# Softmax normalization two blocks later, and a second PSUM bank for the transposes of P

## The edit

In both attentions the reciprocal (Ln, Exp) and the scaling of a block move from the block's own step to the start of the flush of that block, two steps later. The list of pending blocks now carries the count of the exponential instead of that of the scaling. The transposes of a flush go to `ps_pt` or to `ps_b`, by `(ti // 4) % 2` in the causal and `par % 2` in the local attention, each with a guard of its own; the other users of `ps_b` wait for that guard too. The causal part is shown; in the local part the same is done for two heads at once, and the columns of `statc` are laid out 8 to a buffer instead of 4.

```diff
                 def flush_pt(prev):
-                    ti, par, norm_v = prev
+                    ti, par, sum_c = prev
+                    pr.op("scalar", "activation", statc[:, 8 * par + 7:8 * par + 8],
+                          statc[:, 8 * par + 5:8 * par + 6], AF.Ln,
+                          wait=[(Cc, sum_c)], inc=[Cc])
+                    pr.op("scalar", "activation", statc[:, 8 * par + 6:8 * par + 7],
+                          statc[:, 8 * par + 7:8 * par + 8], AF.Exp,
+                          scale=negone[:, :], inc=[Cc])
+                    rc_c = Cc.at()
+                    slen = 128 * (ti + 1)
+                    pr.op("vector", "tensor_scalar",
+                          paO[:, 2048 * par:2048 * par + slen],
+                          paO[:, 2048 * par:2048 * par + slen],
+                          statc[:, 8 * par + 6:8 * par + 7], None, ALU.mult,
+                          wait=[rc_c], inc=[V])
+                    norm_v = V.n
                     sub = ti % 4
+                    gpar = (ti // 4) % 2
+                    bank = ps_pt if gpar == 0 else ps_b
                     for j0 in range(0, ti + 1, 4):
                         jn = min(4, ti + 1 - j0)
                         for j in range(j0, j0 + jn):
                             pr.op("tensor", "matmul",
-                                  ps_pt[:, 128 * (j - j0):128 * (j - j0 + 1)],
+                                  bank[:, 128 * (j - j0):128 * (j - j0 + 1)],
                                   paO[:, 2048 * par + 128 * j:2048 * par + 128 * (j + 1)],
                                   idn[:, :], start=True, stop=True,
-                                  wait=[(V.sem, norm_v)] + gw("ps_pt"), inc=[Tc])
+                                  wait=[(V.sem, norm_v)] + gw(("pt", gpar)) +
+                                       (gw("ps_b") if gpar == 1 else []), inc=[Tc])
                         pr.op("vector", "tensor_copy",
...
-                        guard["ps_pt"] = (V, V.n)
+                        guard[("pt", gpar)] = (V, V.n)
...
                     guard[("st", par)] = (Cc, Cc.n)
-                    pr.op("scalar", "activation", statc[:, 8 * par + 7:8 * par + 8],
-                          statc[:, 8 * par + 5:8 * par + 6], AF.Ln, inc=[Cc])
-                    pr.op("scalar", "activation", statc[:, 8 * par + 6:8 * par + 7],
-                          statc[:, 8 * par + 7:8 * par + 8], AF.Exp,
-                          scale=negone[:, :], inc=[Cc])
-                    rc_c = Cc.at()
-                    pr.op("vector", "tensor_scalar",
-                          paO[:, 2048 * par:2048 * par + slen],
-                          paO[:, 2048 * par:2048 * par + slen],
-                          statc[:, 8 * par + 6:8 * par + 7], None, ALU.mult,
-                          wait=[rc_c] + ([pt_state[par]] if par in pt_state else []),
-                          inc=[V])
-                    pending.append((ti, par, V.n))
+                    pending.append((ti, par, Cc.n))
                     if len(pending) > 2:
                         p_ = pending.pop(0)
                         flush_pt(p_)
```

More of the change, by code:

```diff
@@ L653, in build_program @@
                           qlatT[:, 512 * n:512 * (n + 1)], start=True, stop=True,
-                          wait=[ckv_v, w_l] + gw("ps_b"), inc=[Tc])
+                          wait=[ckv_v, w_l] + gw("ps_b") + gw(("pt", 1)), inc=[Tc])
                     pr.op("vector", "tensor_copy", qlT[:, 512 * n:512 * (n + 1)],
@@ L669, in flush_pt @@
                             pr.op("tensor", "matmul",
-                                  ps_pt[:, 128 * (j - j0):128 * (j - j0 + 1)],
+                                  bank[:, 128 * (j - j0):128 * (j - j0 + 1)],
                                   paO[:, 2048 * par + 128 * j:2048 * par + 128 * (j + 1)],
                                   idn[:, :], start=True, stop=True,
-                                  wait=[(V.sem, norm_v)] + gw("ps_pt"), inc=[Tc])
+                                  wait=[(V.sem, norm_v)] + gw(("pt", gpar)) +
+                                       (gw("ps_b") if gpar == 1 else []), inc=[Tc])
                         pr.op("vector", "tensor_copy",
                               ptGv[:, j0:j0 + jn, 128 * sub:128 * (sub + 1)],
-                              ps_pt[:, 0:128 * jn].rearrange("p (j s) -> p j s", s=128),
+                              bank[:, 0:128 * jn].rearrange("p (j s) -> p j s", s=128),
                               wait=[Tc.at()], inc=[V])
-                        guard["ps_pt"] = (V, V.n)
+                        guard[("pt", gpar)] = (V, V.n)
                     pt_state[par] = (Tc, Tc.n)
@@ L899, in build_program @@
                                       ssrow[:, 512 * n:512 * (n + 1)], start=True,
-                                      stop=True, wait=[V.at()] + gw("ps_b"), inc=[Tc])
+                                      stop=True,
+                                      wait=[V.at()] + gw("ps_b") + gw(("pt", 1)),
+                                      inc=[Tc])
                                 sc = i64[:, :] if side == 0 else onecol_f[:, :]
@@ L940, in flush_prev @@
                     def flush_prev(prev):
-                        cc, w, qi, klo, klen, par, diag_v = prev
+                        cc, w, qi, klo, klen, par, sum_c = prev
+                        pr.op("scalar", "activation",
+                              statc[:, 8 * par + 4:8 * par + 6],
+                              statc[:, 8 * par + 6:8 * par + 8], AF.Ln,
+                              wait=[(Cc, sum_c)], inc=[Cc])
+                        pr.op("scalar", "activation",
+                              statc[:, 8 * par + 4:8 * par + 6],
+                              statc[:, 8 * par + 4:8 * par + 6], AF.Exp,
+                              scale=negone[:, :], inc=[Cc])
+                        rc_c = Cc.at()
+                        for hh in range(2):
+                            pr.op("vector", "tensor_scalar",
+                                  pa4[:, (2 * par + hh) * 1024:
+                                      (2 * par + hh) * 1024 + klen],
+                                  pa4[:, (2 * par + hh) * 1024:
+                                      (2 * par + hh) * 1024 + klen],
+                                  statc[:, 8 * par + 4 + hh:8 * par + 5 + hh],
+                                  None, ALU.mult, wait=[rc_c], inc=[V])
+                        norm_v = V.n
                         nk = klen // 128
+                        gpar = par % 2
+                        bank = ps_pt if gpar == 0 else ps_b
                         for hh in range(2):
@@ L951, in flush_prev @@
                                           idn[:, :], start=True, stop=True,
-                                          wait=[(V.sem, diag_v)] + gw("ps_pt"),
+                                          wait=[(V.sem, norm_v)] + gw(("pt", gpar)) +
+                                               (gw("ps_b") if gpar == 1 else []),
                                           inc=[Tc])
@@ L956, in flush_prev @@
                                           1024 * hh + 128 * (j0 + jn)],
-                                      ps_pt[:, 0:128 * jn], wait=[Tc.at()], inc=[V])
-                                guard["ps_pt"] = (V, V.n)
+                                      bank[:, 0:128 * jn], wait=[Tc.at()], inc=[V])
+                                guard[("pt", gpar)] = (V, V.n)
                         pt_c = V.at()
@@ L1020, in build_program @@
                                     pr.op("vector", "tensor_reduce",
-                                          statc[:, 4 * par + hh:4 * par + hh + 1],
+                                          statc[:, 8 * par + hh:8 * par + hh + 1],
                                           ps_sc[:, 1024 * hh:1024 * hh + klen],
@@ L1031, in build_program @@
                                           AF.Exp,
-                                          bias=statc[:, 4 * par + hh:4 * par + hh + 1],
+                                          bias=statc[:, 8 * par + hh:8 * par + hh + 1],
                                           scale=onecol_f[:, :],
-                                          accum_out=statc[:, 4 * par + 2 + hh:
-                                                          4 * par + 3 + hh],
+                                          accum_out=statc[:, 8 * par + 6 + hh:
+                                                          8 * par + 7 + hh],
                                           wait=[mask_v] + ([pt_state[par]]
@@ L1040, in build_program @@
                                 guard[("st", par)] = (Cc, Cc.n)
[L1041 to L1061, removed]
+                                pending.append((cc, w, qi, klo, klen, par, Cc.n))
                                 if len(pending) > 2:
```

## The computation

```python
# x: (16, 2048, 1024); layer norm and modulation around both parts left out
# 1. latent attention, 16 heads, causal, latent width 128
scores = einsum('bhtl,bsl->bhts', ql, c_kv) / sqrt(64)
scores = where(tril(ones((T, T))), scores, -inf)
attn = softmax(scores, axis=-1)
ctx = einsum('bhts,bsl->bhtl', attn, c_kv)
...
# 2. two layers of: local attention (8 heads of width 64, window 512,
#    one window back), then a gated MLP of width 2730
sim = einsum('bhwid,bhwjd->bhwij', bq, bk)
sim = where(mask, -finfo.max, sim)          # i < j, or i > j + 512
attn = softmax(sim, axis=-1)
out = einsum('bhwij,bhwjd->bhwid', attn, bv)
x = x + out @ wo
x = x + (a * gelu(g)) @ w2 + b2             # a, g from layernorm(shift(x)) @ w1 + b1
```

## The kernel as it stood

| | before |
|---|---|
| time, median of 2 runs | 14859.57 us (14728.07 to 14991.07) |
| the profiled execution's own time | 14790.56 us |
| its span on the slowest core | 14789.0 us |
| granted TensorE clock, mean of that core | 0.619 |
| TensorE matmul busy | 6112.5 us (41%) |
| VectorE busy | 5467.8 us (37%) |
| ScalarE busy | 2314.6 us (16%) |

### One profiled run, no edit

How to read it: one execution, slowest core, us unless ns; L and a number is a source line. 1 busy time by engine, 2 the same in 40 slices (tenths; PEclk the granted TensorE clock), 3 DMA queues, 4 the chain that set the end, 5 groups by cost and what they waited for, 6 DMA issues and landing times. The chain is left out here.

```text
span 14789.0 us, 79130 instructions; the slowest of 8 cores (14698.3 to 14789.0 us)
## 1 busy us (share of the span) xinstructions
PE 6112.5 (41%) x25581; PEld 2454.9 (17%) x25936; DVE 5467.8 (37%) x8300; ACT 2314.6 (16%) x4832; POOL 321.8 (2%) x608
## 2 busy tenths in 40 slices
PE   3333333242345742336623333333233565333455
PEld 0111111011112210112201111110011122111122
DVE  3544444444332135331234444443633221543221
ACT  0122222102210001210112222220122100022110
POOL 0000000000000000000000000000000000000000
PEclk6555555565558865559855555556555787555688
DMA  3000000100002210003220000001000122000123
GB/s 108 0 0 0 0 0 0 49 6 0 0 13 40 50 26 0 0 3 50 41 76 0 0 0 0 0 0 54 0 0 3 27 38 58 3 0 0 20 39 84
DMA packets 118241, 293.89 MB, mean 20 GB/s; under 512 B 34754, under 2 KB 47298, under 8 KB 104386
## 3 DMA queue, kind: packets, MB, share of 16 engines
q0 software_dynamic: 86864, 162.67, 6.9%
q1 hardware_dynamic: 30964, 126.15, 2.5%
HBM read 414.65 MB, written 35.18 MB: 30 GB/s over the span
## 5 line engine op out<-in xcount | busy, mean ns | idle before, releaser
L115 DVE TENSOR_REDUCE s_statc<-ps_sc 128x1 f32<-128x512 f32 (+4 forms) x1792 | 1162.1, 649 | 1179.7 <-PE ps_pt L115 767.2
L115 PE MATMUL ps_pt<-s_idn,paO_b 128*128 128x128 bf16 x4352 | 691.4, 303 | 2161.7 <-DVE ptG_b L115 2161.7
L115 DVE CAST ptG_b<-ps_pt 128x512 bf16<-128x512 f32 (+3 forms) x1280 | 782.9, 612 | 600.2 <-PE ps_pt L115 580.7
L115 ACT ACTIVATE paO_b<-ps_sc,s_statc,s_onecol_f 128x128 bf16<-128x128 f32 (+15 forms) x512 | 643.6, 1257 | 2151.1 <-DVE s_statc L115 2151.0
L115 PEld LDWEIGHTS ps_pt<-s_idn,paO_b 128*128 128x128 bf16 x4352 | 399.0, 131 | 2462.5 <-DVE ptG_b L115 2424.7
L115 DVE TENSOR_SCALAR paO_b<-paO_b,s_statc 128x128 bf16<-128x128 bf16 (+15 forms) x512 | 257.7, 503 | 1106.7 <-ACT s_statc L115 1106.7
L115 PE MATMUL ps_sc<-ckvT_b,qlT_b 128*128 128x512 bf16 (+3 forms) x1228 | 514.1, 536 | 330.6 <-ACT paO_b L115 286.5
L115 PE MATMUL ps_a<-nn_b1L,w1s_b1L 128*128 128x512 bf16 x1380 | 360.5, 405 | 467.2 <-DVE h1b_b1L L115 304.9
L115 PE MATMUL ps_a<-nn_b0L,w1s_b0L 128*128 128x512 bf16 x1380 | 357.3, 402 | 467.7 <-DVE h1b_b0L L115 305.1
L115 PE MATMUL ps_pt<-s_idn,pa_b0L 128*128 128x128 bf16 x1120 | 203.7, 306 | 800.9 <-DVE pt_b0L L115 800.9
L115 PE MATMUL ps_pt<-s_idn,pa_b1L 128*128 128x128 bf16 x1120 | 203.8, 306 | 800.0 <-DVE pt_b1L L115 800.0
(11 more groups left out here) (234 smaller groups left out, 8820.6 us busy)
## 6 DMA issues: line engine op xcount, KB each, us to landing
u_wms<-wmodh SPq DMA_DIRECT2D x8, 3072.0 KB, 12.8
w1s_b0L<-w1a POOLq DMA_DIRECT2D x88, 256.0 KB, 4.0
w1s_b0L<-w1g POOLq DMA_DIRECT2D x88, 256.0 KB, 4.8
w2s_b0L<-w2b POOLq DMA_DIRECT2D x32, 704.0 KB, 6.3
w1s_b1L<-w1a POOLq DMA_DIRECT2D x88, 256.0 KB, 3.9
w1s_b1L<-w1g POOLq DMA_DIRECT2D x88, 256.0 KB, 4.9
w2s_b1L<-w2b POOLq DMA_DIRECT2D x32, 704.0 KB, 6.3
s_xb<-xT SPq DMA_DIRECT2D x16, 1024.0 KB, 14.8
```

The costliest lines, as they stand in the source:

```text
L115: fn = lambda e, m=method, a=args, k=kwargs: getattr(e, m)(*a, **k)
```

## A guess before measuring

Each step of both attentions was taken as one serial chain. Causal +330 and local +175, less 30 given back, made net +475 us on the profiled 14,790; it named 15,280 us, range 15,090 to 15,470.

## Measured

The kernel now needs 3.4% more time.

| | before | after |
|---|---|---|
| time, median | 14847.29 us (14718.58 to 15213.89, 10 runs) | 15244.3 us (15212.81 to 15363.31, 11 runs) |
| ratio of after to before | | 1.0337, 95% interval 1.0292 to 1.0382 |
| profiled execution, its own time | 14790.56 us | 15323.39 us |
| causal attention, both batch elements (core 6 before, core 2 after) | 4501.8 us | 4797.4 us |
| local attention, all four times (the same cores) | 2847.6 us | 3036.6 us |

The change made the kernel slower by 3.4%, by the ratio. In some executions the cores of one die ran longer at a lower granted clock (15016.1 us at 0.606 against 14701.9 us at 0.624 in one execution of the kernel before), which raises a median; the ratios and their intervals leave such executions out.

What follows compares the result with a forecast made beforehand.

Steps and rivals of the forecast that it cites:

- The wait for ScalarE stays on the path: Both attentions: Ln and Exp, issued behind the new block's exponential on in-order ScalarE, keep the 2.16 us mean wait (1106.7 us).
- The second bank hides nothing, since it alternates by block, or by four: Transposes in both attentions: copies within a block keep sharing one bank, so their waits stay; no gain.
- The strongest counter-case: Second bank hides copies' waits, 580.7 us causal and twice 187.4 local; about 14,310 us; faster by over 2%: chance 0.04.
- Causal first copies: Causal attention: first copy of older block waits a round trip, 448 x 0.77 = 345 us, say 330 for small blocks.
- Given back: First two steps of each head lose their ScalarE wait, at most 138 us; next scores still wait, so perhaps 30.
- Local first copies: Local attention: first copies wait a round trip in 256 steps at 0.58 to 0.77 us, 148 to 197, say 175 us.

## Afterwards

### Why the prediction was right

The forecast was 15,280 us (15,090 to 15,470); the median of the changed kernel was 15,244 us, the ratio to the kernel before 1.0337. The mechanism was the forecast one; the nearness of the totals is in part luck, as the sum below shows.

**The main cause.** The flush of a block now begins with its scaling, and its first transposes need that scaling. Before, they had run while VectorE was still reducing the newer block, so the first copy of a flush followed the scaling 0.04 us later; now it waits 0.77 us for four transposes. Over the span the causal copies' waits grew from 580.7 to 909.1 us, the local ones by 87.3 us per batch element, together most of the 484.6 us by which the two attentions grew. With the scaling moved one step ahead of its flush, and all else as changed, the kernel took 14799.63 us (ratio to before 0.9954), and with the scaling back in its own step 14864.8 us (1.0036): without the round trip the loss is gone.

**"The wait for ScalarE stays on the path."** Right. VectorE waited 2.16 us on average for the reciprocal before (1106.7 over 512) and 2.27 us after (1018.0 over 448; the short waits of each head's first two steps are the ones that went). The Ln of a block whose row sum had been ready for two steps started 0.03 us after the end of the new block's exponential and the read of its sum. With Ln and Exp issued behind their own exponential, and only the scaling deferred, the wait vanished and the kernel took 13800.62 us, ratio 0.931. So the same two-step delay is worth 7% or costs 3%, by the place of two 0.2 to 0.3 us instructions in ScalarE's order. The Trainium skill (PSUM — Partial Sum Buffer, section Engine vs sequencer instructions) states that the queues of ScalarE and VectorE are strictly first in, first out; the trace agrees, since the old block's Ln started at 2647.38 us, behind the exponential that had begun at 2645.62 us. It does not test the queue alone: the kernel itself makes each ScalarE operation wait for the one before it.

**"The second bank hides nothing, since it alternates by block, or by four."** Right. With all transposes in one bank the attentions took 7833.5 us, with two 7834.0 us. Inside a block the second group of transposes still waits 0.85 us for the copy of the first. The strongest counter-case, that the bank would take away the copies' 955.5 us of waits (580.7 and twice 187.4), did not come about in any part.

**The sum, term by term.** VectorE's idle time in the stages of the two cores compared, sorted by the operation that it stood before, accounts for the difference.

- *Causal first copies, +330 us expected* (14 of 16 steps in each of 32 heads at 0.77 us, less for small blocks). The idle time before the copies grew by 310.0 us, 599.7 to 909.7. This counts the gaps of 0.04 us that first copies had before and that the sums of waits, with their 328.4 us more, leave out. The 0.77 us holds for a full group of four transposes; a group of one to three costs 0.45 to 0.67 us.
- *Given back, 30 us expected* (the first two steps of each head have no scaling any more, but the next scores still wait for the exponential). The reason was right and nothing was left of the gain: the idle time before the scaling fell by 90.0 us, that before the maxima grew by 89.9. In the second and third step of the heads it went from 2.3 to 93.9 us. The causal stages grew by 295.6 us, 14.3 less than the copies' idle time, by smaller waits that no term named; that the 30 us came near was luck.
- *Local first copies, +175 us expected.* The waits grew by 174.6 us (twice 87.3), the idle time with its small gaps by 167.1. The stages grew by 189.0 us: the idle time before the maxima grew too, by 25.6 us, and that before the scaling fell by 4.2.

That is 484.6 us in the attentions against 475 expected. The totals need a caution. The forecast started from one execution of 14,790 us, 57 us under the median before, and 14,790 and 475 make 15,265, not the 15,280 that it named. The medians of the whole kernel lie only 397 us apart (15244.3 and 14847.29), since the time outside the attentions varies by more than 100 us: on two cores of one execution of the changed kernel it was 7347.3 and 7485.8 us. The range left room for that.

### What to carry to other kernels

To take an engine's wait off the path, issue the producer early and the consumer late; moving both to the late place puts the producer behind newer work in its engine's order, and the wait stays (here 2.27 us on average against 2.16). When an operation is moved later, look at what consumes it: a consumer that had slack before (here transposes done four microseconds early) may now follow directly, and its round trip, 0.77 us for a full group, is paid at every step. A second buffer that alternates at a longer distance than the wait leaves the wait: here it alternated between blocks while the wait was between copies of one block, and it saved nothing. That banks alternating from copy to copy would hide the wait is not shown; no run tried it.

### What the runs showed of the hardware that was not expected

The time of the two attentions, stages made of short dependent steps, hardly varied: three cores of the changed kernel (0, 2 and 5) had spans of 15181.3 to 15321.8 us, but causal stages of 4795.0 to 4798.3 us and local ones of 3034.9 to 3037.7 us. The granted clock was the same on the three in a stage: 0.54 in the first causal one (462 to 2859 us) and 0.50, the lower of its two levels (1.2 of 2.4 GHz), in the first local one (3615 to 4370 us). Between cores 2 and 5 most of the spread sits in one matmul-heavy part, the last MLP. The MLP from its first to its last gated product, in windows of the changed kernel (window, us, busy us and instructions of PE, PEld, DVE, ACT and POOL, granted clock, DMA share, GB/s): the last MLP on core 2, and in the second fence the last two on core 5:

```profile
14329.00:15005.00 676.00, 422.10 (x1745) 168.57 (x1780) 122.61 (x150) 75.13 (x109) 50.81 (x96) 0.92 0.27 44
```

```profile
12047.00:12720.00 673.00, 422.14 (x1780) 167.81 (x1780) 122.44 (x150) 75.30 (x109) 50.88 (x96) 0.92 0.28 45
14351.00:15130.00 779.00, 525.77 (x1781) 191.63 (x1782) 122.78 (x150) 75.32 (x109) 50.68 (x96) 0.76 0.23 39
```

The same work took 676 us at a granted clock of 0.92 and 779 us at 0.76; core 5 had run the same stretch of the layer before in 673 us. These 103 us are most of the 140 us between the two cores' spans. For a change in one stage, that stage's own duration on any core tells more than the time of the whole kernel: the stages agree within 3.3 us on these three cores where whole runs of the changed kernel differ by 150 (15212.81 to 15363.31 us).
